# Eight-core metaformer layer: start loads on another queue, a zero-filled table in DRAM, other orders of stages, and filler matmuls

**Trace summary.** One profiled execution on the slowest core, in us unless ns is written; L12 is line 12 of the kernel. 1 busy time (PEld: TensorE's weight loads), 2 busy tenths in 40 slices (PEclk: granted clock), 3 DMA queues, 4 the chain that ended last, 5 costly groups with the idle time before them and its releaser, 6 DMA issues.

```text
span 337.1 us, 9068 instructions; the slowest of 8 cores (329.8 to 337.1 us)
## 1 busy us (share of the span) xinstructions
PE 236.8 (70%) x2205; PEld 155.1 (46%) x2205; DVE 267.0 (79%) x1028; ACT 236.5 (70%) x667; POOL 189.8 (56%) x338
## 2 busy tenths in 40 slices
PE   0005464756899999805888889888898987787780
PEld 0002121313799999804765555554555543333220
DVE  2598989653146999992487999999999999999872
ACT  1098789662147888871497898888989888866661
POOL 8600000003999889445013487767778777666784
PEclk9999998757699999955597999999999999999997
DMA  6943399563055565086000000000000000000010
GB/s 153 285 137 89 115 39 31 18 193 134 2 170 201 205 220 213 2 247 251 2 2 0 3 32 35 1 34 32 34 32 35 32 22 13 32 34 33 31 65 32
DMA packets 16674, 27.31 MB, mean 81 GB/s; under 512 B 8025, under 2 KB 9583, under 8 KB 16623
## 3 DMA queue, kind: packets, MB, share of 16 engines
q1 hardware_dynamic: 13744, 25.82, 32.2%
q10 hardware_dynamic: 2879, 0.92, 1.1%
HBM read 21.81 MB, written 4.93 MB: 79 GB/s over the span
## 4 chain that ended last, share of the span: by engine, by line
PE 36%; DVE 31%; issue 21%; ACTq 4%; ACT 3%; DVEq 2%; POOL 1%; POOLq 0%
PE PS L1225 16%; DVE work L1147 11%; PE PS L1251 4%; DVE XN L973 3%; DVE stats L930 3%; PE PS L1190 3%; PE PS L1191 3%; DVE mi L1113 2%; PE PS L1299 2%; PE PS L1301 2%; PE PS L1300 2%; PE PS L1233 1%; ACTq L647 1%; DVE stats L1066 1%; PE PS L1250 1%
## 5 line engine op out<-in xcount | busy, mean ns | idle before, releaser
L788 ACT ACTIVATE work<-PS,wsel 128x128 f32<-128x128 f32 x256 | 83.7, 369 | 16.9 <-PE PS L1301 15.5
L1147 DVE SCALAR_TENSOR_TENSOR work<-PS,wsel,work 128x128 f32<-128x128 f32 x256 | 83.2, 339 | 7.7 <-PE PS L1301 2.8
L1299 PE MATMUL PS<-weh,XN 128*128 128x512 f16 x128 | 48.3, 378 | 23.4 <-DVE work L1147 21.7
L1225 PE MATMUL PS<-toep,XN 128*128 128x48 f16 (+1 forms) x1152 | 55.4, 214 | 1.1 <-DVE XN L979 1.1
L1225 PEld LDWEIGHTS PS<-toep,XN 128*128 128x128 f16 x1152 | 55.3, 102 | 1.6 <-issue 1.6
L1301 PE MATMUL PS<-weh,XN 128*128 128x512 f16 x128 | 48.4, 378 | 0.0
L1300 PE MATMUL PS<-wel,XN 128*128 128x512 f16 x128 | 48.4, 378 | 0.0
L582 POOL TENSOR_TENSOR work<-work 128x512 f32<-128x512 f32 x32 | 40.6, 1268 | 3.6 <-ACT work L788 3.3
L1190 PE MATMUL PS<-XN,perm 128*128 128x512 f16 x40 | 23.0, 576 | 21.5 <-DVE XN L973 21.5
L486 POOL MEMSET cga<- 128x49 f32 x1 | 0.1, 140 | 67.0 <-ACT cxT L716 67.0
L1299 PEld LDWEIGHTS PS<-weh,XN 128*128 128x128 f16 x128 | 12.3, 96 | 44.2 <-issue 36.3
(11 more groups left out here) (155 smaller groups left out, 603.1 us busy)
## 6 DMA issues: line engine op xcount, KB each, us to landing
toep<-tap_table SPq DMA_DIRECT2D x64, 169.8 KB
hs<-xb SPq DMA_DIRECT2D x10, 512.0 KB, 5.5
XN<-xt SPq DMA_DIRECT2D x8, 512.0 KB, 9.0
y<-work SPq DMA_DIRECT2D x16, 256.0 KB, 2.0
tap_table<-work SPq DMA_DIRECT2D x8, 89.2 KB, 14.9
raw<-expert_w ACTq DMA_DIRECT2D x1, 512.0 KB
hs<-xb SPq DMA_DIRECT2D x1, 320.0 KB, 3.6
work<-xcorner ACTq DMA_DIRECT2D x1, 91.0 KB
```

The lines of the kernel that those rows point to most:

```text
L788: ins = a.activation(ys[:, r, e * C:(e + 1) * C], PY[2 * (r % 2) + 1][:, e * C:(e + 1) * C], ACT.Copy, scale=wsel[:, n % TD, r, HALF + e:H ...
L1147: v.scalar_tensor_tensor(out=acc[:, n % OD, r], in0=PY[2 * (r % 2)][:, e * C:(e + 1) * C], scalar=wsel[:, n % TD, r, e:e + 1], in1=acc[:, ...
L1225: ins = p.matmul(into[:, :, :, lo:hi], XN[:, c, xl, s * WB:s * WB + NBLK], taps[:, :, :, u:u + hi - lo, wl], start=t == 0, stop=t == len(t ...
L1299: p.matmul(bank, hi, wh[s], start=True, stop=False)
```

**Starting point.**

| what | us |
|---|---|
| median of 3 runs | 339.79 |
| the profiled execution, its own time | 338.75 |
| its span (slowest core, core 6) | 337.1 |
| spans of the eight cores | 329.8 to 337.1 |
| busy on core 6: TensorE / VectorE / ScalarE / GpSimd | 236.8 / 267.0 / 236.5 / 189.8 |
| convolution matmuls, first to last | 86.9 to 142.4 |

**Reference program.**

```python
# x: (4, 128, 128, 128) float32, NHWC. All FFT products are circular depthwise 7x7 convolutions.
def conv_ref(x, A, B, gA, gB, W_out, b_out, T):          # x is already normalised over C
    gate_A = sigmoid(circular_conv(x, gA))
    gate_B = sigmoid(circular_conv(x, gB))
    a_t = ifft_real(A_f) * gate_A                        # nonzero only in a 7x7 corner of the image
    b_t = circular_conv(x, B) * gate_B
    log_z, log_coeffs = -softplus(-a_t), -softplus(a_t)
    log_values = log_z + log(softplus(b_t) + 1e-6)
    h = exp(heinsen_scan_log(T copies of log_coeffs, log_values)[-1])
    return h @ W_out + b_out

def ffn_ref(x, router_w, router_b, expert_w, expert_b):  # 8 experts, 2 chosen
    top_p, top_i = top_k(softmax(x @ router_w + router_b), 2)
    top_p = top_p / sum(top_p)
    expert_out = einsum('bnd,edc->bnec', x, expert_w) + expert_b
    return sum over the chosen two of top_p * expert_out

x = x + conv_ref(layernorm(x), ...)
t = x as tokens
t = t + ffn_ref(layernorm(t), ...)
```

**Change tried.** At the start, the loads of the weights, taps and corner pixels move from ScalarE's DMA queue to the queue of SyncE that loads the image, between image loads 3 and 4 to 5. The table in DRAM gets its all-zero rows from zeroed on-chip memory in two DMAs, and only the seven rows with taps from the table in on-chip memory. In the normalisation, ScalarE takes `ln_high` ahead of `ln_scale`, and VectorE takes `ln_low` ahead of the copies back. In the gates, the negated absolute value of VectorE becomes an absolute value on ScalarE for chunks 0 to 13 (14 and 15 stay on VectorE), the stages stand one iteration closer, the last chunk's `softplus` is written in four pieces, and TensorE's transposes wait for the piece they read. 36 matmuls of 512 columns, whose results are not used, are issued on TensorE between the convolution and the first transpose.

```diff
@@ -137,8 +137,8 @@
         xc = wk[:, 4 * RC:6 * RC].rearrange("p (s r c) -> p s r c", s=2, r=R)
         OD = 3
         outs = wk[:, 6 * RC:(6 + OD) * RC].rearrange("p (s r c) -> p s r c", s=OD, r=R)
-        ysum = wk[:, 9 * RC:10 * RC].rearrange("p (r c) -> p r c", r=R)
-        hT = wk[:, 10 * RC:11 * RC].rearrange("p (r w) -> p r w", r=R)
+        ysum = wk[:, 10 * RC:11 * RC].rearrange("p (r c) -> p r c", r=R)
+        hT = wk[:, 9 * RC:10 * RC].rearrange("p (r w) -> p r w", r=R)
         acc = outs
 
         pj = rw[:, 0:2 * RC].rearrange("p (s r c) -> p s r c", s=2, r=R)
@@ -341,6 +343,7 @@
         CORNER_STEPS = [q for q in range(Q) if q * R // BH > BW - 1 - KS]
         PREP_ALL = 19
         CORNER_TURN = 12
+        LAST_V, H_PIECES = CHUNKS - 2, 4
 
         SETUP_STEPS = 8
         QB = 4
@@ -382,6 +385,7 @@
         W_SCALE, W_HIGH, SPREAD_LOW, TURN_W, W_COPY, BIAS, START_SUM = 14, 12, 12, 8, 9, 3, 3
         SUM_PAIRS, SUM_TILE, FINAL = -8, -12, -23
         VECTOR_STEPS = 4
+        FILLERS = 36
         TURNS = range(-TURN_H, (Q + 2) * R * QUARTERS)
 
         def due(pieces, u):
@@ -409,13 +413,35 @@
                 first = EDGE + (k - 1) * LNB if k else 0
                 sp.dma_start(xload[:, k % XB, 0:slots(k)], xb[:, first:first + slots(k)]).then_inc(x_in[k % XB], 16)
 
-            for k in range(XB):
+            for k in range(3):
                 ln_load(k)
+            for k, src in enumerate((gate_B_kernel, B_kernel, gate_A_kernel, A_kernel)):
+                sp.dma_start(kraw[:, k], src).then_inc(kernels_in, 16)
+            ln_load(3)
+            sp.dma_start(we_raw, expert_w.rearrange("e d c -> d e c")).then_inc(weights_in, 16)
+            sp.dma_start(rw_raw, router_w).then_inc(weights_in, 16)
+            sp.dma_start(w_raw, W_out).then_inc(weights_in, 16)
+
+            sp.dma_start(eb_raw[0:96], bass.AP(tensor=expert_b.tensor, offset=0, ap=[[0, 3 * R], [C, E], [1, C]]))\
+              .then_inc(weights_in, 16)
+            sp.dma_start(brd, bass.AP(tensor=b_out.tensor, offset=0, ap=[[0, 128], [1, C]])).then_inc(weights_in, 16)
+            rb_src = bass.AP(tensor=router_b.tensor, offset=0, ap=[[0, 128], [0, R], [1, E]])
+            sp.dma_start(rb4[:, :, :], rb_src).then_inc(weights_in, 16)
+            sp.dma_start(cx, xcorner.rearrange("(t p) c -> p t c", t=2)).then_inc(corner_in, 16)
+            for k in range(4, XB):
+                ln_load(k)
 
             def table_store(c):
 
-                src = table[c::CH].rearrange("p s j n i -> p (s j) (n i)")
-                sp.dma_start(tbl[:, :, :, c].rearrange("n s j x -> n (s j) x"), src).then_inc(table_out, 16)
+                for s in range(NS):
+                    src = table[c::CH, s, J0:J0 + KS].rearrange("p j n i -> p j (n i)")
+                    sp.dma_start(tbl[:, s, J0:J0 + KS, c], src).then_inc(table_out, 16)
+
+            def zero_rows(j0, j1):
+
+                n = (j1 - j0) * CH * ROW
+                src = toep[0:CHUNKS * NS, TB - 1].rearrange("p w c x -> p (w c x)")[:, 0:n]
+                sp.dma_start(tbl[:, :, j0:j1].rearrange("n s j c x -> (n s) (j c x)"), src).then_inc(zeros_out, 16)
 
             def toep_load(n, g):
 
@@ -429,12 +455,16 @@
                     dst = toep[row + w0 * SH:row + w1 * SH, n % TB, g * GW:(g + 1) * GW]
                     sp.dma_start(dst.rearrange("p w c x -> p (w c x)")[:, 0:RUN], src).then_inc(toep_in[n % TB], 16)
 
+            sp.wait_ge(toep_zero, TB)
+            zero_rows(0, J0)
+            zero_rows(J0 + KS, JT)
             for k in range(XB, LN_STEPS):
                 ln_load(k)
             sp.wait_ge(table_ready, 2 * NS)
             for c in range(CH):
                 table_store(c)
-            sp.wait_ge(table_out, 16 * CH)
+            sp.wait_ge(zeros_out, 16 * 2)
+            sp.wait_ge(table_out, 16 * NS * CH)
             sp.wait_ge(toep_zero, TB)
             for n in range(CHUNKS * WG):
                 toep_load(*divmod(n, WG))
@@ -641,18 +671,6 @@
             a.add_instruction(mybir.InstLoadActFuncSet(
                 name=nc.get_next_instruction_name(), act_func_set_id=LN_EXP_SET, ins=[], outs=[],
                 engine=mybir.EngineType.Activation))
-            for k, src in enumerate((gate_B_kernel, B_kernel, gate_A_kernel, A_kernel)):
-                a.dma_start(kraw[:, k], src).then_inc(kernels_in, 16)
-            a.dma_start(we_raw, expert_w.rearrange("e d c -> d e c")).then_inc(weights_in, 16)
-            a.dma_start(rw_raw, router_w).then_inc(weights_in, 16)
-            a.dma_start(w_raw, W_out).then_inc(weights_in, 16)
-
-            a.dma_start(eb_raw[0:96], bass.AP(tensor=expert_b.tensor, offset=0, ap=[[0, 3 * R], [C, E], [1, C]]))\
-              .then_inc(weights_in, 16)
-            a.dma_start(brd, bass.AP(tensor=b_out.tensor, offset=0, ap=[[0, 128], [1, C]])).then_inc(weights_in, 16)
-            rb_src = bass.AP(tensor=router_b.tensor, offset=0, ap=[[0, 128], [0, R], [1, E]])
-            a.dma_start(rb4[:, :, :], rb_src).then_inc(weights_in, 16)
-            a.dma_start(cx, xcorner.rearrange("(t p) c -> p t c", t=2)).then_inc(corner_in, 16)
             a.wait_ge(consts, 1)
 
             def ln_log_var(k):
@@ -692,11 +710,11 @@
                 ln_log_var(k)
                 ln_root(k)
             for k in range(LN_STEPS):
-                ln_scale(k)
+                if k:
+                    ln_high(k - 1)
                 if k + 2 < LN_STEPS:
                     ln_log_var(k + 2)
-                if k:
-                    ln_high(k - 1)
+                ln_scale(k)
                 if k + 2 < LN_STEPS:
                     ln_root(k + 2)
                 if k >= 3:
@@ -732,18 +750,27 @@
                 a.wait_ge(gate_log, m + 1)
                 a.activation(t_sig[:, m % GD], t_sig[:, m % GD], ACT.Exp, scale=-1.0).then_inc(gate_sig, 1)
 
+            def negative(m):
+
+                a.wait_ge(val, m + 1)
+                wait_from_one(a, h_ready, m - VD + 1)
+                a.activation(t_l[:, m % VD], t_v[:, m % VD], ACT.Abs).then_inc(neg, 1)
+
             def exp_neg(m):
-                a.wait_ge(neg, m + 1)
-                a.activation(t_l[:, m % VD], t_l[:, m % VD], ACT.Exp).then_inc(expn, 1)
+                if m < LAST_V:
+                    a.wait_ge(neg, m + 1)
+                else:
+                    a.wait_ge(neg_v, m - LAST_V + 1)
+                a.activation(t_l[:, m % VD], t_l[:, m % VD], ACT.Exp, scale=-1.0).then_inc(expn, 1)
 
             def log_one(m):
                 a.wait_ge(expn, m + 1)
                 a.activation(t_l[:, m % VD], t_l[:, m % VD], ACT.Ln, bias=1.0).then_inc(logp, 1)
 
             flat = [ct[:, k].rearrange("p i j -> p (i j)") for k in range(4)]
-            for t in range(CHUNKS + 3):
-                for stage, behind in ((gate_e, 0), (gate_l, 1), (exp_neg, 3), (gate_s, 1), (log_one, 3)):
-                    if 0 <= t - behind < CHUNKS:
+            for t in range(CHUNKS + 2):
+                for stage, behind in ((gate_e, 0), (gate_l, 1), (negative, 2), (gate_s, 1), (exp_neg, 2), (log_one, 2)):
+                    if 0 <= t - behind < (LAST_V if stage == negative else CHUNKS):
                         stage(t - behind)
 
                 if t == CORNER_TURN:
@@ -993,6 +1020,8 @@
                 if more:
                     ln_sums(k + 3)
                 ln_apply(k, 0, 1)
+                if k:
+                    ln_low(k - 1)
                 if more:
                     ln_squares(k + 3)
                 if dve_blocks(k) > 1:
@@ -1003,10 +1032,8 @@
                     pieces[k]()
                 if k >= 3:
                     odd_copy(k - 3)
-                if k:
-                    ln_low(k - 1)
+            ln_low(LN_STEPS - 1)
             odd_copy(RB - 2)
-            ln_low(LN_STEPS - 1)
             odd_copy(RB - 1)
 
             def denominator(m):
@@ -1026,15 +1053,18 @@
 
                 v.wait_ge(val, m + 1)
                 v.scalar_tensor_tensor(out=t_l[:, m % VD], in0=t_v[:, m % VD], scalar=-1.0, in1=t_v[:, m % VD],
-                                       op0=ALU.mult, op1=ALU.min).then_inc(neg, 1)
+                                       op0=ALU.mult, op1=ALU.max).then_inc(neg_v, 1)
 
             def softplus(m):
 
                 v.wait_ge(logp, m + 1)
-                v.scalar_tensor_tensor(out=hs[:, :, m * CH:(m + 1) * CH],
-                                       in0=t_v[:, m % VD].rearrange("p (c n) -> p n c", c=CH), scalar=0.0,
-                                       in1=t_l[:, m % VD].rearrange("p (c n) -> p n c", c=CH),
-                                       op0=ALU.max, op1=ALU.add).then_inc(h_ready, 1)
+                pieces = H_PIECES if m == CHUNKS - 1 else 1
+                for k in range(pieces):
+                    px = slice(k * NPX // pieces, (k + 1) * NPX // pieces)
+                    v.scalar_tensor_tensor(out=hs[:, px, m * CH:(m + 1) * CH],
```

(18 more changed lines are left out.)

**Outcome.** The kernel now needs 3.7% less time.

The changed kernel took 327.19 us (median of 4 runs, 326.16 to 327.76) against 339.37 us for the kernel before on the same chips (4 runs, 338.41 to 340.43). The ratio is 0.9633, 95% interval 0.9585 to 0.9681: about 12.5 us less. On the slowest core, core 6 in both profiles, the span went from 337.1 to 326.2 us.

A forecast was written before the change was run, and what follows sets the result against it. It saw no engine full from 60 to 87 us and the rest bound by VectorE; 6 (order) + 3 - 1 (gates) + 4 (fillers) = 12 us less, about 328 us, range 321 to 334 us.

The forecast's parts named there:

- the order of the normalisation: Normalisation before the convolution: with the low half made before the copy, TensorE's turns run back to back; 6 us gained.
- the moved loads: Very start: ScalarE's 13.8 us behind its DMA issues goes, but image loads 4 and 5 queue behind; 0 us.
- the table: DRAM table stores before the convolution: they get shorter, yet the convolution waits for the last turn; 0 us.
- the gates: After the convolution: one iteration less and four pieces give 3 us; ScalarE's sixth operation and late corner chain cost 1 us.
- the fillers: Before the projection: about 8 us of fillers, ending near 150 us, keep the clock up; 4 us over three steps.
- The slower time that the forecast named: Strongest way to a slower time: loads held up, convolution stretched, fillers buying nothing; 342 us, chance of slower 0.04.
- the held-up loads: Part of the slower case, at the start: image loads 4 and 5 behind the weights hold VectorE up by 6 us.
- the stretched convolution: Part of the slower case: the full ScalarE stretches the convolution by 0.5 us a chunk, 8 us.
- a late corner chain: Gates: with ScalarE full from a sixth operation, GpSimd's corner chain may arrive late; 1 us back for both.

**Why the prediction was right, and which terms were not.**

**The total.** The forecast was 328 us (321 to 334) and 327.19 us was measured. It was the sum of four terms: 6 us for the order of the normalisation, 0 for the moved loads and the table, 2 us net for the gates, 4 us for the fillers. The sum held, in part by luck: the order was worth 6 us more than its term, the moved loads lost 4 us against a term of nothing, and the fillers gave some 3 us less than theirs. The slower time that the forecast named, 342 us, does not follow from its own terms either: 339.8 us less 6 for the order and 3 for the gates, with 6 for the held-up loads and 8 for the stretched convolution, is about 345 us.

**The main cause: the order of the normalisation.** The kernel before made TensorE's turn of one block (its permutation matmuls), VectorE's copy of its result, and VectorE's low half of the next block a single chain, so that turns never followed each other directly. With this order alone put into the kernel before, it took 327.36 us, the time of the whole change (327.19 us); with all the rest of the change and the old order it took 339.68 us against 339.71 us for the kernel before. TensorE's wait for low halves, 21.5 us before, is 6.0 us after. The mechanism was forecast, and its size was the mis-sized term: 6 us forecast, 12 us measured. From the start of the last statistics to the convolution it went from 31.8 to 20.6 us in the median core.

The 6 us were not worked out from the waits, and the waits alone give more: on core 6 TensorE waited 21.5 us for low halves before, and 6.0 us for them and 6.7 us for copies after, 8.8 us less. The rest is in the turns themselves. The same 120 matmuls kept TensorE busy for 33.2 us before, 29.9 us in the changed kernel and 29.7 us with the order alone (median core), at a granted clock of 0.76, 0.82 and 0.84 from the first turn to the convolution (between the levels of 1.2 and 2.4 GHz). No run holds the clock apart from the order, and it did not rise everywhere: on core 6 the end of the normalisation went from 0.63 to 0.88, full from about 64 us on, but 42 to 60 us went from 0.89 to 0.65. Of TensorE's clock the Trainium skill ("TensorE: Matmul & The Clock Gate", Part 1) says that "the default state is throttled, and activity releases the throttle"; the end of the normalisation agrees with that, where TensorE is busy for 12.94 of 18 us instead of 17.38 of 27, and 42 to 60 us does not, where it is busy for 11.25 us instead of 10.04. Whether ScalarE's part of the new order (high half ahead of scaling) or VectorE's (low half ahead of the copies) gives the gain was not tried apart.

**The moved loads: 0 forecast, a loss of 4 us measured.** This step failed. The forecast saw that ScalarE's 13.8 us behind its own issues would go and that the fifth and sixth image loads (4 and 5 in the forecast, which counts from zero) would be issued behind the weights, and set the two off to nothing. It named the held-up loads, at 6 us, as the strongest way to a slower time. ScalarE's first logarithm did move from 16.2 to 6.4 us, but VectorE then waited 8.4 us for the fifth image load, which was issued at 12.2 us behind the weights, and the statistics of that load start at 24.0 us instead of 19.8 us on core 6. With the loads put back alone the kernel took 322.40 us (4.1 us less by the ratios). The stores of zero rows, issued while that load is on its way, may have a share in the delay; they were not tried apart. An engine freed early is worth nothing when the next one in the chain is starved.

**The table in DRAM: 0 forecast; nothing at the convolution's start, something inside it.** The forecast said that the convolution waits for the last turn and not for the stores, and for its start that holds. With the new order and the old small stores the kernel took 327.36 us, no longer than the changed one, and its convolution started as early as the turns allow (72.9 to 74.5 us). But the stores kept the DMA share of 44 to 60 us at 1.30 (0.23 in the changed kernel), the first reload was issued only at 63.7 to 66.1 us, and six of eight cores waited for a reload, four of them for 1.2 to 2.5 us. With the short stores and as early a start (the kernel with the loads put back) none did. The slowest core was not among the six, so the kernel's time does not show it. The short stores were not tried alone.

**The gates: 2 us net forecast; 1.5 us directly, 3.8 us as a part of the change.** The end of the convolution to the first transpose went from 11.5 to 10.0 us in the median core; 3 us were forecast for it, and 1 us back. Nearly all of it is the work of the four pieces: the last softplus ends 11.0 us behind the convolution instead of 11.3 us, but the first transpose no longer waits for its end (0.9 us before it, instead of 0.3 us behind). ScalarE's sixth operation did not stretch the convolution (54.9 and 54.4 us). With the gates alone put back the kernel took 330.06 us, more than those 1.5 us explain: since the convolution ends 8 to 9 us earlier than in the kernel before, the old gates run into GpSimd, whose preparation ends just then, and the same stretch takes 13.1 us; the fillers then end 3.7 to 4.9 us ahead of the first transpose, and the projection steps take 1.5 us longer. The forecast named a late corner chain as a risk of the new gates; in fact they are what removes it.

**The fillers: 4 us forecast, about 1 us measured and not resolved.** The step that some 8 us of fillers, ending about 1 us ahead of the first transpose, keep the clock up failed on six of eight cores, the slowest among them. On the slowest they ended 2.3 us ahead of the first transpose, the clock fell to 0.5, and the first four transposes took 1.09 us and not 0.63 us. Without fillers the kernel took 328.11 us (1.4 us more by the ratios, 0.9 us by the medians). With 50 fillers, which reach up to the first transpose, it took 322.56 us: the 4 us are there, once the gap is closed. Some of the difference may be scatter in the arrival of the fifth image load, whose statistics start between 19.8 and 24.5 us on the cores of these three kernels. The median core did profit (first transpose to first expert matmul in 25.6 us instead of 28.8 us before), but the slowest core sets the time.

**What to carry to other kernels.**

Where engines feed each other in a ring and none is full, look for an engine that waits to take over a result before it makes the next input, and let it make the input first; that alone was worth 12 us here. Filler matmuls have to reach up to the first real one on the slowest core: 36 that left a gap of 2.3 us gave about 1 us, 50 that left none some 6 us. A load moved to a quieter queue is only free if what stands behind it there is not the next thing that somebody needs.

**What the hardware showed that was not expected.**

Whether an idle stretch costs the clock is not the same from core to core. In the changed kernel core 3 and core 6 had the same 2.31 us of idle TensorE between fillers and transposes. First core 3, then core 6:

```profile
142.65 0.63 PE L1264 MATMUL PS<-identf,hs 128*128 128x128 f32 x4 [2.31 <-DVE hs L1064]
```

```profile
143.09 1.09 PE L1264 MATMUL PS<-identf,hs 128*128 128x128 f32 x4 [2.31 <-DVE hs L1064]
```

Core 3 kept full clock until 162.6 us, and core 6 fell to half at 142.9 us for 10.2 us. All eight cores had this gap (2.28 to 2.32 us); six fell, 2.1 to 4.9 us after their last filler and for 3 to 14 us, and two did not. What decides it no run here shows, and a kernel timed by its slowest of eight cores takes the worst of the eight.

GpSimd's operations shrank with the new gates. Its busy time was 192.3 us with the old gates and 179.2 us with the new ones (median core, the rest of the change alike); its longest 128x49 operation took 5.4 to 5.5 us on all eight cores with the old gates, and 1.2 us at most on all eight with the new ones. VectorE's negation read two operands from on-chip memory, and so did its softplus, beside which a 128x49 operation of GpSimd that takes 0.35 us alone took 5.46 us (the kernel with the old gates, core 7):

```profile
140.38 5.46 POOL L649 TENSOR_SCALAR ct<-ct 128x49 f32<-128x49 f32 x1 [0.15 <-POOL ct L645]
...
142.11 3.53 DVE L1055 SCALAR_TENSOR_TENSOR hs<-work 128x512 f32<-128x512 f32 x3
```

In the changed kernel, whose last softplus comes in four pieces, the same operation took 0.95 us beside them (core 6):

```profile
140.49 3.55 DVE L1064 SCALAR_TENSOR_TENSOR hs<-work 128x512 f32<-128x512 f32 x6
...
141.88 0.95 POOL L649 TENSOR_SCALAR ct<-ct 128x49 f32<-128x49 f32 x1 [0.16 <-POOL ct L653]
```

The Trainium skill ("SBUF — State Buffer", SBUF: two separate sides) describes a port pair that VectorE and GpSimd share, as an exclusive lock held for a whole instruction, also by a VectorE operation with two on-chip inputs against a GpSimd read. The 5.46 us agree with that, as the operation ends only 0.2 us after the last of VectorE's; no run here isolated it, and none tells the moved negation from the four pieces.
